# The transposed mask fetched by columns in a graph-attention kernel

**Trace summary.** How to read it: one execution, slowest core, us unless ns; L and a number is a source line. 1 busy time by engine, 2 the same in 40 slices (tenths; PEclk the granted TensorE clock), 3 DMA queues, 4 the chain that set the end, 5 groups by cost and what they waited for, 6 DMA issues and landing times.

```text
span 3221.1 us, 55704 instructions
## 1 busy us (share of the span) xinstructions
PE 3134.9 (97%) x17312; PEld 2626.2 (82%) x17312; DVE 2647.4 (82%) x8429; ACT 2526.8 (78%) x6552; POOL 1659.0 (52%) x2967
## 2 busy tenths in 40 slices
PE   2899999999999999999999999999999999999997
PEld 2688888888888888888888888888888888888886
DVE  7688888888888888888888888888888888888885
ACT  3778878887887887887887887788788788788784
POOL 5455555555555555545545555555555555554552
PEclk8899999999999999999999999999999999999998
DMA  3000000000000000000000000000000000000000
GB/s 129 22 27 26 23 27 24 25 27 23 27 27 23 26 27 23 26 27 23 26 23 27 26 23 27 24 26 27 23 26 27 23 26 27 23 26 26 25 19 17
DMA packets 60071, 88.91 MB, mean 28 GB/s; under 512 B 6624, under 2 KB 23136, under 8 KB 59776
## 3 DMA queue, kind: packets, MB, share of 16 engines
q1 hardware_dynamic: 59776, 85.35, 8.4%
HBM read 51.77 MB, written 33.55 MB: 26 GB/s over the span
## 4 chain that ended last, share of the span: by engine, by line
PE 96%; DVE 2%; ACT 1%; POOL 0%; DMA 0%; issue 0%; SPq 0%; DVEq 0%; ACTq 0%
PE ps_bank L476 22%; PE ps_bank L478 22%; PE ps_bank L477 22%; PE ps_bank L601 4%; PE ps_bank L669 4%; PE ps_bank L680 4%; PE ps_bank L612 4%; PE ps_bank L497 2%; PE ps_bank L490 2%; PE ps_bank L491 2%; PE ps_bank L492 2%; PE ps_bank L660 2%; PE ps_bank L618 2%; PE ps_bank L703 1%; DVE sb_h L1144 1%; DVE sb_h L1133 1%
## 5 line engine op out<-in xcount | busy, mean ns | idle before, releaser
L1078 POOL TENSOR_TENSOR sb_val_lo<-sb_h,sb_val_hi 128x512 fp32r<-128x512 f32 x128 | 165.1, 1290 | 669.5 <-DVE sb_s L1378 661.5
L476 PE MATMUL ps_bank<-sb_w_hi,sb_hT_hi 128*128 128x512 f32 x1024 | 422.2, 412 | 0.0
L476 PE MATMUL ps_bank<-sb_w_hi,sb_mix_hi 128*128 128x512 f32 x1024 | 415.7, 406 | 1.9 <-DVE sb_mix_lo L1213 1.6
L478 PE MATMUL ps_bank<-sb_w_hi,sb_hT_lo 128*128 128x512 f32 x1024 | 404.7, 395 | 0.0
L478 PE MATMUL ps_bank<-sb_w_hi,sb_mix_lo 128*128 128x512 f32 x1024 | 404.6, 395 | 0.0
L477 PE MATMUL ps_bank<-sb_w_lo,sb_hT_hi 128*128 128x512 f32 x1024 | 404.0, 395 | 0.0
L477 PE MATMUL ps_bank<-sb_w_lo,sb_mix_hi 128*128 128x512 f32 x1024 | 403.8, 394 | 0.0
L1094 POOL TENSOR_TENSOR sb_h<-sb_x,sb_h 128x512 f32<-128x512 f32 x128 | 163.9, 1281 | 274.7 <-ACT sb_h L853 274.7
L897 ACT ACTIVATE sb_h<-ps_bank 128x512 f32<-128x512 f32 x128 | 76.6, 598 | 247.6 <-PE ps_bank L478 247.6
L476 PE MATMUL ps_bank<-sb_w_hi,sb_h_hi_b 128*128 128x512 f32 x512 | 234.4, 458 | 0.0
L478 PEld LDWEIGHTS ps_bank<-sb_w_hi,sb_mix_lo 128*128 128x128 f32 x1024 | 191.9, 187 | 47.1
(11 more groups left out here) (246 smaller groups left out, 10497.5 us busy)
## 6 DMA issues: line engine op xcount, KB each, us to landing
sb_x<-in_x SPq DMA_DIRECT2D x128, 256.0 KB, 2.7
out<-sb_x SPq DMA_DIRECT2D x128, 256.0 KB, 2.0
sb_adj_i<-in_adj SPq DMA_DIRECT2D x128, 64.0 KB, 2.1
sb_x<-in_w SPq DMA_DIRECT2D x3, 1024.0 KB, 5.7
sb_sc<-in_w SPq DMA_DIRECT2D x3, 256.0 KB, 6.3
sb_att<-in_w SPq DMA_DIRECT2D x3, 256.0 KB, 6.1
sb_val3a<-in_w SPq DMA_DIRECT2D x3, 256.0 KB, 5.9
sb_val3b<-in_w SPq DMA_DIRECT2D x3, 256.0 KB, 6.2
```

The source lines that it names most:

```text
L476: pe.matmul(dst[:], a, wh[:, k, q * F:(q + 1) * F], start=(k == 0), stop=False)
L478: return pe.matmul(dst[:], b, wh[:, k, q * F:(q + 1) * F], start=False, stop=(k == n - 1))
L1078: pool.tensor_tensor(val_lo2[:], h2[:], val_hi2[:].bitcast(F32), ALU.subtract).then_inc(val2_lo_done, 1)
```

**Timings so far.**

- time, median of 3 runs: 3225.99 us (3224.88 to 3226.04)
- the profiled execution's own time: 3222.88 us
- its span in the profile: 3221.1 us
- busy, PE: 3134.9 us (97%)
- busy, DVE: 2647.4 us (82%)
- busy, ACT: 2526.8 us (78%)
- busy, POOL: 1659.0 us (52%)
- moved by DMA: 88.91 MB in 60071 packets

**Reference program.**

```python
# block 0, with h = relu(layernorm(x))
e = leaky(s_i[:, :, None] + s_j[:, None, :])
e = where(adj > 0, e, -9e15)
attention = softmax(e, axis=1)
x = x + leaky(einsum('bij,bjf->bif', attention, Wh))
# blocks 1 and 2
scores = where(adj == 0, NEG_INF, leaky(e_i[:, :, None] + e_j[:, None, :]))
attention = softmax(scores, axis=2)
# block 3, two layers, 4 heads and then 1
mask = (adj > 0) | eye(N)[None]
attn = softmax(where(mask[..., None], e, NEG_INF), axis=1)
```

**Modification.** The transposed mask is no longer made from `adj_i`. A second transfer, issued right behind the plain load of the mask, reads the same 128 x 128 integers of DRAM by columns, with an access pattern whose last step is a row of 128 integers, into a new tile `adj_t` of two slots. VectorE makes `m_t` from `adj_t` directly, and `m_self` from `m_t` in SBUF. The matmul, its PSUM tile, the copy by ScalarE and three semaphores go. Two unused helpers on TensorE are added, and `att3` is declared ahead of `sc3`.

```diff
--- before.py
+++ after.py
@@ -114,7 +114,7 @@
         x2 = sb("x2", [P, 2, F])
         x3 = sb("x3", [P, 4, F])
         m_nat = sb("m_nat", [P, 4, P])
-        m_le0 = sb("m_le0", [P, P])
+        adj_t = sb("adj_t", [P, 2, P], I32)
         m_t = sb("m_t", [P, 2, P])
         m_self = sb("m_self", [P, 4, P])
         st0 = sb("st0", [P, 2, 6])
@@ -184,8 +184,8 @@
         mov = sb("mov", [P, H, P], F32R)
         junk_a = sb("junk_a", [P, F])
         junk_b = sb("junk_b", [P, F])
+        att3 = sb("att3", [P, H, P])
         sc3 = sb("sc3", [P, H, P])
-        att3 = sb("att3", [P, H, P])
         val3a = sb("val3a", [P, F])
         h4_hi_a = sb("h4_hi_a", [P, F], F32R)
         h4_lo_a = sb("h4_lo_a", [P, F], F32R)
@@ -196,7 +196,7 @@
 
         ps_prod3b = ps_v0b = ps_v2a = bank("bank0")
         ps_y1 = ps_z2 = ps_att2 = ps_rows3 = ps_z3 = ps_v1b = ps_vfc = bank("bank1")
-        ps_mask = ps_mix3b = bank("bank2")
+        ps_mix3b = bank("bank2")
         ps_mixT0 = ps_prod3a = bank("bank3")
         ps_prod4 = ps_v1a = bank("bank4")
         ps_z0 = ps_y0 = ps_att3 = ps_mix3a = bank("bank5")
@@ -216,9 +216,7 @@
         x_load_done = [sem(f"x_load_done{k}") for k in range(2)]
         adj_load_done = [sem(f"adj_load_done{k}") for k in range(2)]
         mask_nat_done = sem("mask_nat_done")
-        mask_le0_done = sem("mask_le0_done")
-        mask_turn_done = sem("mask_turn_done")
-        mask_self_done = sem("mask_self_done")
+        adjt_load_done = [sem(f"adjt_load_done{k}") for k in range(2)]
         stats0_done = sem("stats0_done")
         moments0_done = sem("moments0_done")
         vareps0_done = sem("vareps0_done")
@@ -391,6 +389,11 @@
                         sp.wait_ge(mask_nat_done, g1.count(back=2))
                     sp.dma_start(adj_i[:, g1.slot, :], g1.row(adj)).then_inc(adj_load_done[g1.slot], 16)
 
+                if g1:
+                    with nc.allow_non_contiguous_dma(reason="the mask is wanted by columns"):
+                        ins = sp.dma_start(adj_t[:, g1.slot, :], g1.row(adj).rearrange("m n -> n m"))
+                    ins.then_inc(adjt_load_done[g1.slot], 16)
+
                 if g3 and g3.first:
                     sp.wait_ge(pool_setup_done, 11)
                     sp.dma_start(att3[:].rearrange("p h n -> p (h n)"), in_chunks(w4)[:, 7, :]).then_inc(w4_loaded, 16)
@@ -491,6 +494,16 @@
                 pe.matmul(dst[:], att_hi[:], val_lo[:], start=False, stop=False)
                 return pe.matmul(dst[:], att_lo[:], val_hi[:], start=False, stop=True)
 
+            def mix_head(dst, val_hi, val_lo, att_hi, att_lo):
+                pe.matmul(dst, val_hi, att_hi, start=True, stop=False)
+                pe.matmul(dst, val_hi, att_lo, start=False, stop=False)
+                return pe.matmul(dst, val_lo, att_hi, start=False, stop=True)
+
+            def keep_warm(dst, n):
+
+                for _ in range(n):
+                    pe.transpose(dst[:, 0:P], eye[:], eye[:])
+
             def score_rows():
                 for c in range(C):
                     for part in (hT_hi3, hT_lo3):
@@ -525,14 +538,6 @@
                     pe.wait_ge(h4a_lo_done, g4.count())
                     product(ps_prod4, h4_hi_a, h4_lo_a, 0, w_hi[4], w_lo[4], 0, 0, C4)
 
-                if g0:
-                    pe.wait_ge(mask_le0_done, g0.count())
-                    if g0.has_past(1):
-                        pe.wait_ge(mask_self_done, g0.count(back=1))
-                    if g0.has_past(4):
-                        pe.wait_ge(h4b_lo_done, g0.count(back=4))
-                    pe.transpose(ps_mask[:, 0:P], m_le0[:], eye[:]).then_inc(mask_turn_done, 1)
-
                 if g4:
                     product(ps_prod4, h4_hi_a, h4_lo_a, 1, w_hi[4], w_lo[4], 1, 0, C4)
 
@@ -663,8 +668,6 @@
                 if g3:
                     pe.wait_ge(val3b_bias_done, g3.count())
                     pe.wait_ge(att3_copy_done, g3.count())
-                    if g3.has_next(3):
-                        pe.wait_ge(mask_self_done, g3.count(back=-3))
                     for f in range(C):
                         mm = pe.matmul(ps_mix3b[:, f * P:(f + 1) * P], val3b[:, f * P:(f + 1) * P], att3[:, 2 + f // 2, :], start=True, stop=True)
                     mm.then_inc(mix3b_done, 1)
@@ -803,10 +806,6 @@
                 if g1 and g1.first:
                     act.wait_ge(w4x_load_done, 16)
                     act.activation(w_hi[4][:, 0:4, :], x3[:], ACT.Copy).then_inc(act_setup_done, 1)
-
-                if g0:
-                    act.wait_ge(mask_turn_done, g0.count())
-                    act.activation(m_t[:, g0.slot, :], ps_mask[:, 0:P], ACT.Copy)
 
                 if g2:
                     act.wait_ge(recip2_done, g2.count())
@@ -1241,6 +1240,7 @@
                     dve.tensor_scalar(bias4[:], bias4[:], -2.0, None, ALU.add)
 
                 if g1:
+                    dve.wait_ge(adj_load_done[g1.slot], g1.slot_count())
                     dve.tensor_scalar(m_nat[:, g1.ring, :], adj_i[:, g1.slot, :], 0, -BIG, ALU.is_equal, ALU.mult).then_inc(mask_nat_done, 1)
 
                 if g3:
@@ -1249,8 +1249,8 @@
                     dve.bn_aggr(mv3[:, g3.slot, :], st3[:, g3.slot, :]).then_inc(moments3_done, 1)
 
                 if g0:
-                    dve.wait_ge(adj_load_done[g0.slot], g0.slot_count())
-                    dve.tensor_scalar(m_le0[:], adj_i[:, g0.slot, :], 0, -BIG, ALU.is_le, ALU.mult).then_inc(mask_le0_done, 1)
+                    dve.wait_ge(adjt_load_done[g0.slot], g0.slot_count())
+                    dve.tensor_scalar(m_t[:, g0.slot, :], adj_t[:, g0.slot, :], 0, -BIG, ALU.is_le, ALU.mult)
 
                 if g4:
                     dve.wait_ge(prod3b_3_done, g4.count())
@@ -1266,7 +1266,7 @@
                 if g1:
                     if g1.has_past(4):
                         dve.wait_ge(max4_done, g1.count(back=4))
-                    dve.tensor_tensor(m_self[:, g1.ring, :], ps_mask[:, 0:P], noteye[:], ALU.mult).then_inc(mask_self_done, 1)
+                    dve.tensor_tensor(m_self[:, g1.ring, :], m_t[:, g1.slot, :], noteye[:], ALU.mult)
 
                 if g5:
                     dve.wait_ge(val4_hi_done, g5.count())
```

**Estimate beforehand.** TensorE bounds the kernel before; after the change a serial loop through the transfer does: 1 + 2 + 32 + 17 us give 52 us a graph, 6,650 us for 128. Forecast 6,600 us, range 4,500 to 9,300 us.

**Outcome.** The edit cost 15.0% of the run time.

The changed kernel takes 3709.87 us (3688.7 to 3727.78, 4 runs) where the kernel before takes 3225.43 us: a ratio of 1.1503, 95% interval 1.1476 to 1.153. Slower was forecast, but at 6,600 us, with 4,500 us as the least.

What follows compares the result with a forecast made beforehand.

Steps and rivals of the forecast that it cites:

- What bounds it: In the mask load's loop: about 7 us from issue to VectorE's reading; beyond that VectorE and the next issue wait.
- The price of a small packet: In the mask's transfer by columns: 31 ns for each 4-byte packet, so 1,024 packets of an engine take 32 us.
- bound for cheap packets: In the transfer by columns: at 15 ns a packet the kernel takes about 4,500 us, the low end of the range.
- its own sum: Per graph, the serial loop: issue 1 us, store and plain mask 2 us, columns 32 us, rest 17 us: 52 us.
- The rest of the turn: From VectorE's reading of the mask (1212.50) to the start of the next issue (about 1229.4): 17 us.
- a small addition: On TensorE, idle over half of the loop: its granted clock may fall and add a little; no size given.
- The saving: On TensorE: one 128x128 transpose less per graph, about 0.11 us, 14 us at most for 128 graphs, 0.4%.
- The other side: In the transfer by columns: packets under 4 ns land inside the 7 us, giving about 3,213 us; chance of faster 0.03.

**Why the prediction had the right sign and the wrong size.**

**The cause.** The kernel handles one graph per turn of its pipeline. The fetch of the mask by columns takes 11.76 us on average from issue to use, and VectorE would use it 6.8 us after the issue if it had not to wait. VectorE stalls, and since SyncE's next issue waits for VectorE's last sum of the turn, every graph pays. With the fetch issued one turn earlier and every packet kept, the kernel took 3235.91 us in place of 3709.87; with the same bytes moved by rows, which leaves the mask untransposed, it took 3211.07 us. The kernel before took 3225.43 us.

**What bounds it: right.** It was said that the slack is about 7 us, that nothing is fetched further ahead, and that past it the turn becomes a serial loop through the transfer. The chain has the transfer at 39%, and the loop adds up on the timelines: 0.88 + 11.76 + 15.53 = 28.17 us.

**The price of a small packet: this step failed.** The prediction took 31 ns, measured over a mixture that was mostly 512-byte packets, and let it stand for 4 bytes on the ground that such a packet might be cheaper or dearer. While only columns move, from 1208 to 1217 us and in the next turn from 1236 to 1242 us, the queue of the changed kernel shows (packets, MB, share of 16 engines):

```profile
q1 hardware_dynamic: 15157, 0.06, 91.4%
...
q1 hardware_dynamic: 12108, 0.05, 144.6%
```

The first line gives 8.7 ns for each (0.914 x 16 x 9 us / 15,157). So the 1,024 packets of an engine take 8.9 us of its time and not 32. In the second the packets' times overlap, as the share is above 100%, and the same division gives 11.5 ns; but one packet passed per 7.9 ns on each engine there, against one per 9.5 ns in the first. The price is thus known to about 1 ns either way. The prediction's bound for cheap packets was 15 ns, too high: a 4-byte packet costs 22 ns less than the 31, so most of the 31 went with the bytes of the longer packets. At 8.7 ns its own sum gives 0.9 + 2 + 8.9 + 17 = 28.8 us a turn, 3,690 us for 128, within 1% of the measured time. That it comes so close is partly luck. A turn takes 28.17 us and not 28.8: the 2 us that were put down to the store and the plain mask ahead in the queue are 2.9 us (11.76 less 8.9), and the 17 us are 15.5. And filling and draining the pipeline takes 272 us outside of the 122 steady turns, where the sum has six turns, 173 us.

**The rest of the turn: two smaller errors that oppose each other.** The 17 us from VectorE's reading of the mask to SyncE's next issue were taken as fixed. VectorE had idled in them, so a late start shrinks them: from 16.53 us by rows to 14.66 us in the turns at full clock. Over one such stretch VectorE was idle for 2.3 of 16.53 us by rows, and for 0.6 of 14.65 us in the changed kernel. A stall of 4.88 us on average thus costs 3.1 us. In the other direction the clock, named as a small addition, falls in some of TensorE's pauses, and costs 0.86 us per turn: with 24 transposes that nothing uses put into the pause, the kernel went from 3709.87 to 3634.33 us, and the granted clock from 0.95 to 1.00 between 1200 and 1800 us.

**Where the loss lies.** Against the kernel that moves the same bytes by rows, 499 us: 122 steady turns at 28.17 in place of 24.20 us give 484, of which 105 are the clock and the rest the stall; the first output store comes 15 us later (173.79 against 158.56 us) as the start-up fetches columns too. The two profiles' spans differ by 501 us.

**The saving: right, as far as is shown.** At most 14 us were forecast for the transpose taken off TensorE; the kernel that moves the mask by rows, which drops it too, took 3211.07 us where the kernel before took 3223.8 us beside it, 12.7 us less. No run drops the transpose alone.

**The other side.** It was said that packets under 4 ns would be needed to come out ahead. With half as many packets, of 8 bytes and 9.0 ns, which puts the mask's values in another order, the kernel took 3214.4 us, ahead by 0.3%. That is the same 4.5 ns per 4 bytes: the winning side was a factor of two away in the price of a run, where the prediction, at 31 ns against 4, had put it a factor of eight away.

**What to carry to other kernels.**

Before a transfer of many short runs is put in, write down two numbers from the trace: the time between its issue and its first reader, and runs per engine times the price of one run; a price read from longer packets can be far too high (31 ns here against 8.7), so take the bytes out of it first. A load that sits on a loop through its own reader costs in every turn: here a stall of 4.88 us cost 3.1 us of it, and issuing the load one turn ahead removed that without making it faster. Keep such a load away from start-up, where the loads behind it in the queue waited 10 to 14 us for their issue.

**What the runs showed of the hardware.**

- A packet of 4 bytes took 8.7 ns of a DMA engine and one of 8 bytes 9.0 ns, with the source read in steps of 512 bytes. In every other turn of a row of eight the packets of 4 bytes passed faster, one per 7.7 to 7.9 ns on each engine in place of 9.4 to 9.5, with their times overlapping; why is open.
- 16 engines busy for half of the span with 2.1 million packets slowed the compute engines by next to nothing when the columns were issued one turn earlier: the turn was 24.24 us with them and 24.20 us without (mean of 122 turns each).
- Behind a transfer of 16,384 runs, SyncE's next issue took 10 to 14 us instead of 0.4 when it came at once (seven issues in two kernels).
- TensorE's clock fell in pauses inside a turn in which it was otherwise busy all the time. The pause's length alone does not tell: the clock fell to 0.50 as a pause of 2.49 us ended in one turn (at 2272 us), and the part of the turn after it stretched to 16.59 us; at a pause of 3.52 us in another (at 1677 us) it stayed at 1.00, and that part took 14.64 us. What else decides stays open.
- With the columns issued one turn earlier, the profile's granted clock reads 0.95 throughout the steady part, and yet the turn and the matmuls (395 ns) are as short as at 1.00 with the load by rows. The reading goes with that execution and not with the kernel: its mean clock is 0.941 at 3240.15 us, and the three others of the same kernel had 0.988 to 0.989 at 3235.3 to 3236.3 us. What the reading means stays open.
